# Attention scores of two slots on the two halves of the array, and the gate multiplied in the evacuation

## What was changed

On odd steps the scores of two slots, s and s + 1, are made together: both masks, then partitions 0 to 63 for slot s alternating with partitions 64 to 127 for slot s + 1, each into its own bank; b_out; then the other half of each. VectorE and ScalarE take maxima, biases and exponentials of both slots on the even steps, with the q and k copies and the square between the two groups of exponentials. In the step with gelu ScalarE does the next step's copies and square ahead of it. The three gate products are made first and evacuated to GS; gelu follows; the three linear products are then evacuated by an instruction that adds the bias and multiplies by GS into HT, which now has two buffers. GpSimd's multiplication and the tile LS are gone. Lags and positions move.

```diff
-LAG_ADD, ..., LAG_T, LAG_QK, LAG_S, LAG_EXP, LAG_SUM, LAG_PR, LAG_PT, LAG_AV = 2, 5, 6, 8, 9, 10, 11, 12, 13, 14, 15
-LAG_V, LAG_VR = 11, 12
+LAG_ADD, ..., LAG_T, LAG_S, LAG_EXP, LAG_SUM, LAG_PR, LAG_PT, LAG_AV = 2, 5, 6, 8, 11, 12, 12, 13, 14, 15
+LAG_V, LAG_VR = 12, 13
-UP_AT, GELU_AT, GATE_AT, DOWN_AT = 45, 51, 52, 55
+XNT_AT, UP_AT, GELU_AT, DOWN_AT = (39, 40, 43, 44), (47, 48, 49, 52, 53, 54), 50, 58
-            return b, k // 2, 1 - k % 2
+            return b, k % 3, 1 - k // 3
...
-        LS = sb("LS", [P, 3, CT * P])
-        HT = sb("HT", [P, 3, CT * P])
+        HT = sb("HT", [P, 2, 3, CT * P])
...
-                        pool.tensor_tensor(HT[:, :, cols], GS[:, :, cols], LS[:, :, cols], ALU.mult).then_inc(h_ready, 1)
...
+                def score(s, hh, pr, w):
...
+                    return mm(S2[rows, s % 2, i * KEYS:(i + 1) * KEYS], QT[dims, s % 4, pr, rows], keys,
+                              start=False, stop=True, skip_group_check=True)
+
+                def scores(s, first):
+
                     for pr in range(2):
                         for w in range(WINS):
+                            score(s, first, pr, w)
+                            last = score(s + 1, 1 - first, pr, w)
                     return last
 
                 s = m - LAG_S
-                if slot_active(s):
+                pair = slot_active(s) and s % 2 == 0
+                if pair:
...
-                    pe.wait_ge(qkT_ready, N(s) + 1)
+                    pe.wait_ge(qkT_ready, N(s) + 2)
                     if s >= 2:
-                        pe.wait_ge(exp_done, N(s) - 1)
-                    mm(S2[:, s % 2, 0:GH * KEYS], IDB[:, :], MASK[:, kind, :], start=True, stop=False, skip_group_check=True)
+                        pe.wait_ge(exp_done, N(s))
+                    for b in range(2):
+                        mm(S2[:, b, 0:GH * KEYS], IDB[:, :], MASK[:, kind, :], start=True, stop=False, skip_group_check=True)
                     scores(s, 0).then_inc(scores_half, 1)
...
+                if pair:
+                    s = m - LAG_S
+                    pe.wait_ge(scores_half, N(s) // 2 + 1)
+                    scores(s, 1).then_inc(scores_done, 1)
...
-                s = m - LAG_S
-                if slot_active(s):
-                    pe.wait_ge(scores_half, N(s) + 1)
-                    scores(s, 1).then_inc(scores_done, 1)
...
+                held, holds = block_at(m - 1, GELU_AT) is not None, block_at(m, GELU_AT) is not None
+                if s % 2 == 0:
+                    values(m)
+                    exponentials(s)
+                    queries_keys(m)
+                    squares(m)
+                    exponentials(s + 1)
+                    if holds:
+                        values(m + 1)
+                        squares(m + 1)
+                        queries_keys(m + 1)
+                elif not held:
+                    values(m)
+                    squares(m)
+                    queries_keys(m)
...
-                    act.wait_ge(fill_read, FILL[h, BLOCK * b + UP_AT + 5])
+                    act.wait_ge(fill_read, fills(h * HBLOCKS + b, 2))
...
-                s = m - LAG_EXP
-                if slot_active(s):
+                for s in (m - LAG_EXP, m - LAG_EXP + 1):
+                    if (m - LAG_EXP) % 2 or not slot_active(s):
+                        continue
...
-                    dve.tensor_scalar((LS, GS)[part][:, k, :], QK2[:, (m + 1) % 2, :], B1[:, k, l, part:part + 1], None, ALU.add).then_inc(fill_read, 1)
+                    made, bias = QK2[:, (m + 1) % 2, :], B1[:, k, l, part:part + 1]
+                    if part:
+                        dve.tensor_scalar(GS[:, k, :], made, bias, None, ALU.add).then_inc(fill_read, 1)
+                    else:
+                        B = h * HBLOCKS + b
+                        dve.wait_ge(gelu_ready, B + 1)
+                        dve.scalar_tensor_tensor(HT[:, B % 2, k, :], made, bias, GS[:, k, :], ALU.add, ALU.mult).then_inc(fill_read, 1)
```

More of the change, by code:

```diff
@@ L39 @@
 HBLOCKS = HTILES // CT
-LAG_ADD, LAG_RN, LAG_KN, LAG_T, LAG_QK, LAG_S, LAG_EXP, LAG_SUM, LAG_PR, LAG_PT, LAG_AV = 2, 5, 6, 8, 9, 10, 11, 12, 13, 14, 15
-LAG_V, LAG_VR = 11, 12
+LAG_ADD, LAG_RN, LAG_KN, LAG_T, LAG_S, LAG_EXP, LAG_SUM, LAG_PR, LAG_PT, LAG_AV = 2, 5, 6, 8, 11, 12, 12, 13, 14, 15
+LAG_V, LAG_VR = 12, 13
 XT_AHEAD = 3
 QKR_RING, XTF_RING, WQ_RING = 7, 5, 2 * GROUPS
-STATS_AT, RSTD_AT, NEWTON_AT, XN_AT, XNT_AT, XNH_AT, XNL_AT = 20, 33, 34, 35, 36, 43, 44
-UP_AT, GELU_AT, GATE_AT, DOWN_AT = 45, 51, 52, 55
-WVO_AT, WVLOAD_AT, TAB_AT, W1_AT, ROWS_AT = 9, 14, 37, 37, 6
+STATS_AT, RSTD_AT, NEWTON_AT, XN_AT, XNH_AT, XNL_AT = 21, 34, 35, 36, 45, 46
+XNT_AT, UP_AT, GELU_AT, DOWN_AT = (39, 40, 43, 44), (47, 48, 49, 52, 53, 54), 50, 58
+WVO_AT, WVLOAD_AT, TAB_AT, W1_AT, ROWS_AT = 10, 15, 37, 40, 6
 WQHI_AT, WQLO_AT, WQLOAD_AT = (20, 28, 36, 44), (22, 30, 38, 46), (12, 20, 28, 36)
-FIRST, END = -4, SLOTS + 54
+FIRST, END = -4, SLOTS + 56
 NEG = -1.0e30
@@ L83, in xn_item @@
     for i in range(CT):
-        b = block_at(m, XNT_AT + 2 * i)
+        b = block_at(m, XNT_AT[i])
         if b is not None:
@@ L98, in up_item @@
     for k in range(6):
-        b = block_at(m, UP_AT + k)
+        b = block_at(m, UP_AT[k])
         if b is not None:
-            return b, k // 2, 1 - k % 2
+            return b, k % 3, 1 - k // 3
 def wvo_item(m):
@@ L129, with fills @@
 SEG, FILL = running(has_segment), running(has_fill)
+def fills(B, k):
+    return FILL[B // HBLOCKS, BLOCK * (B % HBLOCKS) + UP_AT[k]]
 def carried(t):
@@ L223, in build @@
         MRAW = flat(GS, 0, 3 * GH * KEYS).rearrange("p (a b) -> p a b", a=3)
-        WA, WAT = [flat(t, 0, 3 * P).rearrange("p (a b) -> p a b", a=3) for t in (GS, LS)]
+        WA, WAT = [flat(t, 0, 3 * P).rearrange("p (a b) -> p a b", a=3) for t in (GS, HT)]
         GX, GXT = [flat(t, 0, SEQ).rearrange("p (a b) -> p a b", a=TPS) for t in (QKC, QKS)]
@@ L256, in build @@
         xn_ready = sem("xn_ready"); xnT_ready = sem("xnT_ready"); xn_high = sem("xn_high"); xn_low = sem("xn_low")
-        gelu_ready = sem("gelu_ready"); h_ready = sem("h_ready"); x_new = sem("x_new")
+        gelu_ready = sem("gelu_ready"); x_new = sem("x_new")
         shift_f = [sem(f"shift_f{i}") for i in range(4)]
@@ L354, in _ @@
                 if h == 0:
-                    sp.wait_ge(h_ready, HTILES)
+                    sp.wait_ge(fill_read, FILL[0, BLOCK * (HBLOCKS - 1) + UP_AT[5]])
                     for i, w in enumerate((wq, wk, wv)):
@@ L454, in slot @@
                             if L >= 1:
-                                pool.wait_ge(gelu_ready, h * HBLOCKS + CT * l)
+                                pool.wait_ge(fill_done, fills(L * CT - 1, 5))
                             pool.tensor_tensor(hi, raw, ONE[:, 0:1].to_broadcast([P, HID]), ALU.mult).then_inc(w1_ready, 1)
@@ L518, in slot @@
                         L = B // CT
-                        pe.wait_ge(h_ready, CT * B + i + 1)
+                        pe.wait_ge(fill_read, fills(B, 5))
                         if b % CT == 0 and i == 0:
@@ L522, in slot @@
                         for k, (lo, r) in enumerate(HCH):
-                            last = mm(MISC, HT[0:r, k, i * P:(i + 1) * P], W2[0:r, L % 2, k, :], start=(k == 0), stop=(k == 2))
+                            last = mm(MISC, HT[0:r, B % 2, k, i * P:(i + 1) * P], W2[0:r, L % 2, k, :], start=(k == 0), stop=(k == 2))
                     s = m - LAG_PT
@@ L556, in joined @@
                     return last
-                def scores(s, hh):
+                def score(s, hh, pr, w):
                     T, g = s // GROUPS, s % GROUPS
@@ L561, in scores @@
                     base = (t % 2) * P
-                    dims = slice(DH * hh, DH * hh + DH)
+                    dims, rows, i = slice(DH * hh, DH * hh + DH), slice(w * WIN, (w + 1) * WIN), 2 * hh + pr
+                    keys = KT[dims, g * 2 + pr, :]
+                    if w or t % 2:
+                        keys = keys[:, base + (w - 1) * WIN:base + (w + 1) * WIN]
+                    else:
+                        other = 2 * P // WIN if t % TPS == 0 else 2 * P // WIN - 1
+                        keys = keys.rearrange("p (a b) -> p a b", b=WIN)[:, 0:other + 1:other, :]
@@ L572, in scores @@
-                            i = 2 * hh + pr
-                            last = mm(S2[rows, s % 2, i * KEYS:(i + 1) * KEYS], QT[dims, s % 4, pr, rows], keys,
-                                      start=False, stop=True, skip_group_check=True)
+                            score(s, first, pr, w)
+                            last = score(s + 1, 1 - first, pr, w)
                     return last
                 s = m - LAG_S
-                if slot_active(s):
+                pair = slot_active(s) and s % 2 == 0
@@ L710, in N @@
                     return h * SLOTS + n
-                s = m - LAG_VR
-                if slot_active(s):
[L713 to L720, removed]
@@ L721, in slot @@
```

(38 more changed lines are left out.)

## The program it belongs to

```python
x = x + 0.5 * ffn(layernorm(x))          # six layers
x = x + attention(layernorm(x))          # softmax over 1024 keys
x = x + 0.5 * ffn(layernorm(x))          # six layers, the same weights

# one layer of ffn
q, k = l2norm(q) * q_scale, l2norm(k) * k_scale        # 16 heads of 64, of shift_tokens(x) @ Wqkv
q, k = rotary(q, scale), rotary(k, 1 / scale)
sim = einsum('bhwie,bhwje->bhwij', q, keys_of_own_and_previous_window) * 8      # windows of 32
x = softmax(masked(sim)) @ v @ Wo + x
xn = layernorm(shift_tokens(x)) * g + bln
a, gate = split(xn @ W1 + b1, 2)                       # 341 each
x = a * gelu(gate) @ W2 + b2 + x
```

## Baseline

| what | before |
|---|---|
| time, median of 3 runs | 4003.78 us (3992.22 to 4009.86) |
| profiled execution | 4001.63 us, span 3999.6 us |
| busy share: PE, DVE, ACT, POOL | 93%, 74%, 71%, 64% |
| mean granted TensorE clock | 0.957 |
| chain that ended last | PE 83%, ACT 9%, issue 3%, DVE 3% |
| score matmuls (L573) | 24576 instructions in 768 slots, 12% of the chain |

### Profiler output for the unedited kernel

One profiled execution on the slowest core, in us unless ns is written; L12 is line 12 of the kernel. 1 busy time (PEld: TensorE's weight loads), 2 busy tenths in 40 slices (PEclk: granted clock), 3 DMA queues, 4 the chain that ended last, 5 costly groups with the idle time before them and its releaser, 6 DMA issues.

```text
span 3999.6 us, 175835 instructions
## 1 busy us (share of the span) xinstructions
PE 3726.4 (93%) x72227; PEld 2840.1 (71%) x72227; DVE 2944.1 (74%) x8367; ACT 2836.1 (71%) x10178; POOL 2562.8 (64%) x3274
## 2 busy tenths in 40 slices
PE   6999999999999999999669999999999999999997
PEld 4777777777777777777447777777777777777775
DVE  6877777777777777775457877777777777777773
ACT  3877776776777777776227777777777777777774
POOL 5766775775676676675106766766766765766663
PEclk8999999999999999999789999999999999999997
DMA  2001001001000100100001001001001001000000
GB/s 80 15 14 26 15 10 29 18 10 29 18 10 19 26 13 19 25 12 7 3 6 36 9 17 28 13 16 28 12 15 27 15 15 26 15 15 9 11 8 15
DMA packets 167546, 73.30 MB, mean 18 GB/s; under 512 B 117720, under 2 KB 164320, under 8 KB 166752
## 3 DMA queue, kind: packets, MB, share of 16 engines
q1 hardware_dynamic: 166752, 62.07, 6.3%
HBM read 35.81 MB, written 1.05 MB: 9 GB/s over the span
## 4 chain that ended last, share of the span: by engine, by line
PE 83%; ACT 9%; issue 3%; DVE 3%; POOL 1%; DMA 0%; SPq 0%; DVEq 0%; POOLq 0%
PE b_v L635 18%; PE b_s L573 12%; PE b_out L603 11%; PE b_t L537 9%; PE b_qk L495 7%; PE b_qk L496 4%; PE b_qk L497 4%; PE b_pt L528 4%; PE b_qk L622 3%; PE b_pt L523 3%; PE b_s L584 2%; ACT GS L762 2%; PE b_qk L555 2%; ACT PR L727 2%; PE b_qk L624 2%
## 5 line engine op out<-in xcount | busy, mean ns | idle before, releaser
L727 ACT ACTIVATE PR<-b_s,BIAS,RN 128x64 f32<-128x64 f32 x3072 | 1209.1, 412 | 66.5 <-DVE BIAS L849 63.5
L714 ACT ACTIVATE VR<-b_v 128x512 f32<-128x512 f32 x768 | 458.5, 597 | 836.6 <-PE b_v L635 835.9
L405 POOL TENSOR_TENSOR PR<-PR,RSUM 128x256 f32<-128x256 f32 x768 | 472.1, 615 | 887.6 <-DVE RSUM L923 887.6
L411 POOL TENSOR_TENSOR QKR<-QKC,QKS 128x512 f32<-128x512 f32 x768 | 983.8, 1281 | 16.5 <-DVE QKS L867 12.9
L635 PE MATMUL b_v<-WVO,XTF 128*32 128x128 f32 x24576 | 854.6, 281 | 0.0
L635 PEld LDWEIGHTS b_v<-WVO,XTF 128*32 128x32 f32 x24576 | 690.9, 113 | 106.5 <-issue 97.2
L845 DVE TENSOR_REDUCE b_s<-b_s 128x4 f32<-128x256 f32 x768 | 330.6, 430 | 559.3 <-PE b_s L573 556.0
L573 PE MATMUL b_s<-KT,QT 64*32 64x64 f32 x24576 | 669.9, 225 | 0.0
L727 ACT ACTIVATION_READ_ACCUMULATOR PR<-b_s,BIAS,RN 128x1 f32 x3072 | 648.1, 211 | 0.0
L573 PEld LDWEIGHTS b_s<-KT,QT 64*32 64x32 f32 x24576 | 417.2, 108 | 321.1 <-issue 315.8
L537 PE MATMUL b_t<-IDF,QKR 128*128 128x128 f32 x3072 | 478.6, 279 | 123.3 <-ACT KT L720 123.3
(11 more groups left out here) (141 smaller groups left out, 6287.7 us busy)
## 6 DMA issues: line engine op xcount, KB each, us to landing
WQR<-wqkv SPq DMA_DIRECT2D x48, 256.0 KB, 3.1
XSA<-X SPq DMA_DIRECT2D x384, 32.0 KB
XSA<-X SPq DMA_DIRECT2D x384, 31.8 KB
WVT<-wvt SPq DMA_DIRECT2D x12, 512.0 KB, 4.5
WO<-wo SPq DMA_DIRECT2D x12, 512.0 KB, 5.7
XSA<-X SPq DMA_DIRECT2D x336, 0.2 KB
W<-w SPq DMA_DIRECT2D x12, 341.0 KB, 3.5
W<-w SPq DMA_DIRECT2D x12, 128.0 KB
```

The lines of the kernel that those rows point to most:

```text
L405: pool.tensor_tensor(pr, pr, RSUM[:, s % 4, :].unsqueeze(1).unsqueeze(3).to_broadcast([P, 2, GH, WIN]), ALU.mult).then_inc(probs_ready, 1)
L411: pool.tensor_tensor(QKR[:, n % QKR_RING, :], QKC[:, n % 2, :], QKS[:, n % 2, :], ALU.add).then_inc(rot_added, 1)
L727: e = A(PR[:, s % 4, :, i, :], S2[:, s % 2, i * KEYS:(i + 1) * KEYS].rearrange("p (a b) -> p a b", a=2), ACT.Exp, bias=BIAS[:, s % 2, i:i ...
```

## Expected

TensorE was taken to bound the slots, through the chain of waits between its pieces. Sum: 4004 - 220 (scores) + 34 (waits for exponentials) - 20 (waits for KT) = 3798 us; predicted 3800 us, range 3690 to 3960.

## Timing with the edit

Faster: a run takes 5.3% less time than it did.

The kernel after takes 3791.28 us (median of 4 runs, 3786.47 to 3795.55) against 4002.49 us before (4 runs): ratio 0.9474, 95% interval 0.9449 to 0.9498, about 211 us less.

What follows compares the result with a forecast made beforehand.

Steps and rivals of the forecast that it cites:

- The score pieces: Score matmuls on TensorE: a pair saves 0.72 us if halves stream, 0.30 if they queue; 220 us taken over 384 pairs.
- Gelu: TensorE's 123 us of waits for KT, mostly behind gelu: 20 us taken back, as copies run ahead and GpSimd gating goes.
- The wait for the exponentials: Next pair's masks wait for ScalarE's run, 5.0 us against TensorE's 4.7: 0.35 us in 96 pairs, 34 us.
- The multiplication in the evacuation: Gating on GpSimd goes: named with copies ahead of gelu for the 20 us taken back from waits for KT.
- The chance of a slower kernel: Halves only queue (115 us saved), every pair waits 0.6 us for exponentials (230 us): about 4120 us; slower 0.13.

## Review

### Why the sum was right and its terms were not

The main cause: of the 211 us, about 144 us come from the two halves of the array working on scores at the same time, and about 120 us from ScalarE making the next step's copies ahead of gelu, while the rest of the change costs about 53 us. With the scores of both slots kept on one half, the kernel took 3936.05 us in place of 3791.28; with the copies behind gelu, 3912.16 us; with both undone, 4050.76 us, 1.3% above the kernel before. In ratios 0.0133 - 0.036 - 0.030 = -0.053, which is the measured 0.9474.

- **The score pieces.** The prediction put the saving per pair of slots at 0.30 us if the instructions of the two halves only queue, at 0.72 us if they stream together, and took 220 us over all 384 pairs, a value between. They stream together. A piece of 32 instructions takes 0.38 us on the chain where a piece of 16 took 0.36, so a pair saves 4 x 0.36 - 2 x 0.38 = 0.68 us, 261 us over all pairs. On one half the same 32 instructions take 0.62 us: 0.20 us a pair, or 77 us, are saved merely by making one piece of two, and the halves give the other 184 us, of which 145 us arrive in the time. Taking off the 0.22 us that one instruction lasts, their starts spread over 0.69 - 0.22 = 0.47 us on one half and 0.45 - 0.22 = 0.23 us on two, a factor of two. The Trainium skill, in TensorEngine Tiling (Array Packing), section Theoretical Speedup, puts a small dimension of at most 64 at "Up to 2×"; the trace agrees, with 0.47 against 0.23 us. The Trainium skill, on the same page, Gotcha 1, says that different row tiles write to different banks, which is what pairing two slots provides; no run here had both halves make scores into one bank at once.
- **Gelu.** This is the step that failed. The prediction took back 20 us of the 123 us of waits for KT, and had no term for the clock. The order around gelu gave about 120 us. The wait for KT did fall, from 123.3 to 1.5 us, but TensorE does not stand still less for it: behind each gelu there are now three stops of 1.48, 0.40 and 0.57 us, 2.45 us together, in place of one of 2.57 us, and over the whole kernel its idle time grew from 273 to 349 us. What went is the half clock. Before, 38 of 42 stops of 2.57 to 3.17 us came with 3.4 or 6.8 us at a granted clock of 0.50, 164 us together, in which at most 82 us are lost; after, the clock stays at 1.00 there. Putting the copies back behind gelu cost 121 us: 78 us of busy time, with the half clock back at all 42 gelus (205 us together), and 42 us of idle time. Replacing gelu in the kernel before by a copy, which leaves gelu out, gained 125 us. Gelu holds ScalarE for about 4.1 us: two table loads of 1.28 us around 1.49 us. The Trainium skill, in ScalarE: Activation LUTs, section What ACT_TABLE_LOAD costs, has about 1283 ns for one load, as here, and about 1380 ns of drain added to it; here the load starts 0.02 us after the instruction ahead of it ends, and gelu 0.02 us after the load ends, so no such drain shows.
- **Moving the copies without the pairing.** In the kernel before, the same move of the VR, QT and KT copies alone made it slower, 4032.44 us against 4002.53: gelu started later, as the copies ahead of it waited for b_v, behind gelu stood another step's exponentials and square, and the wait for the next KT grew to 145.9 us in total. With pairs, the step behind gelu has its copies and square done already and no exponentials of its own. That this is why the move pays there is read from the two traces; no run changed it alone.
- **The wait for the exponentials.** Predicted: a run of about 5.0 us on ScalarE from the end of b_v to the next masks, against 4.7 us of TensorE's work, so 0.35 us in 96 pairs, 34 us of waits (5.0 - 4.7 gives 0.30 us, or 29 us). The run was 4.9 us in the trace. The waits were 56.8 us, 0.37 us each in 154 pairs, not in 96: the mechanism was right, the number of pairs too small.
- **What was left out.** The up products now wait 72.9 us for VectorE to read their bank, the q and k products 16.5 us for the gated evacuation to HT and 17 us more for VectorE to empty the bank of the joined weights. The prediction had no term for these. The first two belong to the new order around gelu: with the copies behind gelu the first is 10.7 us, with both parts undone 6.6 us, and the second appears in neither trace, so the 120 us are net of them. Of the 53 us that the rest of the change costs, the trace with both parts undone shows 29.9 us of waits of the masks and the 17 us; that part was not taken further apart.
- **The multiplication in the evacuation.** The prediction named it beside the copies as a reason for its 20 us. By itself it is worth nothing that shows: with GpSimd multiplying again the kernel took 3786.79 us.
- **The sum.** 3800 us against 3791.28 us, and that is luck: two gains taken too small (41 us in the scores, about 100 us at gelu) and costs taken too small (34 us where 163 us of new waits came) cancelled. The chance of a slower kernel hung on halves that only queue, which the 0.38 us rules out.

### What to carry to other kernels

Where matmuls fill only half of the array's rows, pair two independent ones on the two halves with different banks; look first at how much of a piece is the spread of its starts, as only that part is halved (0.47 to 0.23 us here), while some 0.15 us of start and drain stayed (0.38 - 0.23 and 0.62 - 0.47). Where an engine has a long rare operation, ask what stands behind it as well as ahead of it: here doing the next copies first helped in the kernel whose step behind gelu was nearly empty, and not in the other. Price a stop of TensorE with the clock stretch that comes with it: here that stretch, and not the idle time, was most of what the new order gave back.

### What the runs showed of the hardware that was not expected

A stop of TensorE of 2.57 us was followed by 6 us at a granted clock of 0.50, with TensorE busy all of that time, and one of 3.51 us (with the copies put behind gelu) in the same way; with stops of 1.48, 0.40 and 0.57 us within 6.1 us at the same place the clock stayed at 1.00. In the kernel before, 38 such stretches cost up to 75% of the stops themselves (82 us against 109). Matmuls of the two row halves overlapped without visible cost: 32 started within 0.23 us, where 32 on one half took 0.47, each still 0.22 us long.
